# Row-wise softmax in the last attention of a four-layer graph network: near scores kept, tiles turned by TensorE

**Profile.** The page is one execution under the profiler, slowest core; times in us unless marked ns, Lnnn a source line. Parts: engine busy times, 40 slices in busy tenths (PEclk is TensorE's granted clock), DMA queues, the critical chain, the costliest instruction groups (busy, mean ns, idle before and its releaser), DMA issues.

```text
span 3274.0 us, 48101 instructions
## 1 busy us (share of the span) xinstructions
PE 2679.2 (82%) x15179; PEld 2000.2 (61%) x15300; DVE 1875.1 (57%) x5359; ACT 1365.2 (42%) x2633; POOL 690.7 (21%) x554
## 2 busy tenths in 40 slices
PE   1577898989889798879989888978979898897757
PEld 1465667675666667566766657666766757674433
DVE  4445656565666666566666656666565656564332
ACT  1233454534444453544445453444445344442322
POOL 0213122221212221221212222121222223120110
PEclk9889999999999898999989998999989999997867
DMA  3000101111010101101010110101010110101010
GB/s 117 1 7 7 37 17 34 26 28 27 14 41 20 37 17 34 27 13 41 14 37 17 34 27 23 31 15 37 17 41 19 34 27 8 39 14 30 18 35 17
DMA packets 73391, 88.31 MB, mean 27 GB/s; under 512 B 15616, under 2 KB 47360, under 8 KB 73088
## 3 DMA queue, kind: packets, MB, share of 16 engines
q1 hardware_dynamic: 73088, 84.60, 9.7%
HBM read 25.30 MB, written 8.39 MB: 10 GB/s over the span
## 4 chain that ended last, share of the span: by engine, by line
issue 49%; PE 24%; POOL 13%; DVE 7%; ACT 3%; SPq 1%; DMA 1%; POOLq 0%; DVEq 0%; another core or an unknown queue 0%; ACTq 0%
PE a_bank L815 8%; POOL xp L552 5%; PE c_bank L420 3%; PE a_bank L420 2%; PE c_bank L1030 2%; POOL bp L578 1%; POOL bp L557 1%; POOL o_x L573 1%; POOL y_x L589 1%; PE c_bank L951 1%; POOL b_norm_t L545 1%; PE c_bank L1008 1%; POOL o_x L563 1%; SPq L504 1%; ACT b_tile L681 1%
## 5 line engine op out<-in xcount | busy, mean ns | idle before, releaser
L815 PE MATMUL a_bank<-whx,xp 128*128 128x259 f32 x2048 | 537.5, 409 | 61.9 <-DVE wh L1230 28.1
L1325 DVE CUSTOM_DVE_ANT_0 c_bank<-mask_n,c_bank 128x512 f32<-128x512 bf16 x512 | 352.1, 698 | 409.5 <-PE c_bank L951 406.8
L552 POOL TENSOR_TENSOR xp<-xp,mask_t 128x512 f32<-128x512 f32 x256 | 293.2, 1162 | 1320.9 <-DVE xp L1207 1320.9
L815 PEld LDWEIGHTS a_bank<-whx,xp 128*128 128x128 f32 x2048 | 401.8, 203 | 153.8 <-DVE wh L1230 32.9
L734 ACT ACTIVATE yp<-c_bank 128x512 f32<-128x512 f32 x512 | 298.1, 594 | 399.8 <-PE c_bank L967 204.6
L951 PE MATMUL c_bank<-ks,qs 96*128 96x512 f32 x512 | 267.6, 541 | 117.8 <-DMA ks<-qk_part 103.1
L420 PE MATMUL a_bank<-wo_hi,a_fr 128*128 128x258 f32 x1024 | 253.2, 327 | 47.7 <-DVE a_fr L1168 42.1
L965 PE MATMUL c_bank<-qs,ks 98*128 98x512 f32 x512 | 254.4, 508 | 30.2 <-DMA qs<-negm 11.9
L981 PE MATMUL c_bank<-yp,ones 128*32 128x512 f32 x1024 | 260.8, 607 | 4.7 <-issue 4.7
L982 PE MATMUL c_bank<-yp,y_v 128*32 128x512 f32 x1024 | 260.9, 607 | 0.0
L951 PEld LDWEIGHTS c_bank<-ks,qs 96*128 96x128 f32 x512 | 101.1, 206 | 236.4 <-DMA ks<-qk_part 84.7
(11 more groups left out here) (215 smaller groups left out, 5441.9 us busy)
## 6 DMA issues: line engine op xcount, KB each, us to landing
qs<-qk_part SPq DMA_DIRECT2D x384, 64.0 KB, 2.0
ks<-qk_part SPq DMA_DIRECT2D x384, 64.0 KB, 2.0
x_in<-in_x_dram SPq DMA_DIRECT2D x16, 512.0 KB, 3.8
b_tile<-in_x_dram SPq DMA_DIRECT2D x16, 512.0 KB, 3.8
out_dram<-y_x SPq DMA_DIRECT2D x16, 512.0 KB, 2.9
qs<-negm SPq DMA_DIRECT2D x256, 2.0 KB
whx<-in_w_heads_dram SPq DMA_DIRECT2D x2, 512.0 KB, 4.3
yp<-in_adj_dram SPq DMA_DIRECT2D x1, 1024.0 KB, 8.3
```

Of the source, the lines that this page charges most:

```text
L552: pool.tensor_tensor(xp[:, n % XRING, :], xp[:, n % XRING, :], mask_t[:, j, :], ALU.add)\
L815: last = pe.matmul(bank_at("a", "pv", h, i)[:, 0:D + 3], t, whx[:, j, h, 0:D + 3], start=(j == 0), stop=(j == NI - 1))
L1325: dve.tensor_tensor_reduce(tile[:, :], mask_n[:, i, :], tile[:, :], 1.0, LOWEST, ALU.add, ALU.max, max_t[:, (h // 2) % 2, (h % 2) * NI + i ...
```

**Old kernel.**

| what | value |
|---|---|
| time, median of 3 runs | 3280.78 us (3280.47 to 3280.88) |
| profiled execution: its own time, and its span | 3275.81 us, 3274.0 us |
| TensorE matmul busy | 2679.2 us (82%) |
| VectorE busy | 1875.1 us (57%) |
| ScalarE busy | 1365.2 us (42%) |
| from 250 to 2900 us: matmul busy, granted clock | 2290.34 of 2650 us, 0.94 |
| exponentials of the far scores (L734, ScalarE) | 512 of 594 ns |
| near maxima (L1325, VectorE) | 512 of 698 ns, and 512 reads of 142 ns |
| chain that ended last: "issue", PE, POOL | 49%, 24%, 13% |

**Computes.**

```python
q = split_heads(h @ Wq.T + bq)
k = split_heads(h @ Wk.T + bk)
v = split_heads(h @ Wv.T + bv)
scores = jnp.einsum('bhqd,bhkd->bhqk', q, k) * scale
mask = (adj == 0)[None, None, :, :]
scores = jnp.where(mask, -jnp.inf, scores)
attn = jax.nn.softmax(scores, axis=-1)
out = jnp.einsum('bhqk,bhkd->bhqd', attn, v)
out = out.transpose(0, 2, 1, 3).reshape(b, n, D_MODEL)
return out @ Wo.T + bo
```

**Change tried.** For a group of 4 heads, two row tiles are one block. Near scores come straight from the queries' and keys' parts, in three matmuls of contraction 32 a head, with two heads' matmuls alternating on different partitions (row groups) and banks. VectorE's masked reduction now stores the negated masked scores with their minimum; ScalarE takes the exponential in place, with the row sum accumulated; TensorE transposes the tile in quarters; ScalarE copies the result; values are multiplied with 256 columns, four heads in four column groups. The far scores, the mask matmul, the product with ones and the stacking transfers are gone. The order of the engines' steps (RUNS) is new, and some steps of a chain are placed a turn ahead (AHEAD). The two rows of chain b's `rows` steps change places.

```diff
-            def c_near(b, h, i):
-                slot = h % QRING
-                pe.wait_ge(*emptied("c", b, "near", h, i))
-                if i == 0:
-                    pe.wait_ge(*stacked(b, h))
-                pe.matmul(bank_at("c", "near", h, i)[:, :], qs[0:3 * DH, slot, i * P:(i + 1) * P], ks[0:3 * DH, slot, :],
-                          start=True, stop=True).then_inc(full("c", "near", h, i), 1)
...
-            def c_far(b, h, k):
...
-                pe.matmul(bank_at("c", "far", h, k)[:, :], ks[0:3 * DH + 2, slot, k * P:(k + 1) * P],
-                          qs[0:3 * DH + 2, slot, :], start=True, stop=False)
-                pe.matmul(bank_at("c", "far", h, k)[:, :], ident_b[:, :], mask_t[:, k, :], start=False, stop=True)\
...
-                    pe.matmul(into[q_sum, :], ones[:, :], probs, start=(k == 0), stop=(k == NI - 1))
-                    last = pe.matmul(into[q, :], y_v[:, k, h * DH:(h + 1) * DH], probs, start=(k == 0), stop=(k == NI - 1))
...
+            def c_near(b, k, pair, r):
+                for w in (0, 1):
+                    pe.wait_ge(*emptied("c", b, "near", k, pair, r, w))
...
+                for q, kk in ((0, 2), (0, 3), (1, 2)):
+                    for w in (0, 1):
+                        rows_of = slice(DH * (2 * pair + w), DH * (2 * pair + w + 1))
+                        last = pe.matmul(bank_at("c", "near", k, pair, r, w)[:, :], qk_part[rows_of, q, i * P:(i + 1) * P],
+                                         qk_part[rows_of, kk, :], start=(q == 0 and kk == 2), stop=(q == 1))
...
+            def c_across(b, k, half, h):
...
+                for j in (0, 1):
+                    for r in (0, 1):
+                        at = (2 * half + j) * P
+                        last = pe.transpose(bank_at("c", "across", k, half, h)[:, (2 * j + r) * P:(2 * j + r + 1) * P],
+                                            y_p[:, m + 2 * r, at:at + P], ident[:, :])
...
+            def c_pv(b, k, half):
...
+                for j in (0, 1):
+                    for h in range(G):
+
+                        d = (g * G + h) * DH
+                        last = pe.matmul(into[DH * h:DH * (h + 1), :], y_v[:, 2 * half + j, d:d + DH],
+                                         y_pt[:, h, 2 * j * P:2 * (j + 1) * P], start=(half == 0 and j == 0),
+                                         stop=(half == 1 and j == 1))
...
-                dve.tensor_tensor_reduce(tile[:, :], mask_n[:, i, :], tile[:, :], 1.0, LOWEST, ALU.add, ALU.max,
-                                         max_t[:, (h // 2) % 2, (h % 2) * NI + i:(h % 2) * NI + i + 1])\
+                dve.tensor_tensor_reduce(y_p[:, m, :], mask_n[:, 2 * (k % 2) + r, :], bank_at("c", "near", k, pair, r, w)[:, :],
+                                         -SCALE, -LOWEST, ALU.add, ALU.min, y_negmax[:, k, m:m + 1])\
...
+                act.activation(y_p[:, m, :], y_p[:, m, :], ACT.Exp, bias=y_negmax[:, k, m:m + 1], scale=-1.0,
+                               accum_out=y_sums[:, g, 2 * (k % 2) + r, h:h + 1]).then_inc(S["c_prob"], 1)
...
+                act.activation(y_pt[:, h, :], bank_at("c", "across", k, half, h)[:, :], ACT.Copy).then_inc(S["c_crossed"], 1)
...
+AHEAD = {
+    "pe": {"a": 0, "b": 1, "c": 0},
+    "dve": {"a": 2, "b": 1, "c": 2},
+    "act": {"a": 3, "b": 4, "c": 5},
+    "pool": {"a": 5, "b": 7, "c": 2},
+    "sp": {"a": 1, "b": 1, "c": 1},
+}
...
             def b_rows(b):
+                pe.wait_ge(*emptied("b", b, "rows", "brow"))
+                pe.wait_ge(*after("b_small", b, 6))
+                broadcast("b", lambda i: BT["b"][:, i, 0:1], ("rows", "brow"))
                 pe.wait_ge(*emptied("b", b, "rows", "arow"))
-                pe.wait_ge(*after("b_small", b, 6))
                 broadcast("b", lambda i: BT["a"][:, i, 0:1], ("rows", "arow"))
-                pe.wait_ge(*emptied("b", b, "rows", "brow"))
-                broadcast("b", lambda i: BT["b"][:, i, 0:1], ("rows", "brow"))
```

More of the change, by code:

```diff
@@ L121, in qk @@
         return out
[L123 to L130, removed]
-        return out
[L133 to L138, removed]
@@ L140, in c_steps, with near, across @@
-    PAIRS = NG * G // 2
-    s += qk(0) + stack(0) + stack(1) + stack(2) + stack(3)
+    def near(k, pair):
+        out = []
+        for r in range(2):
+            n = 4 * pair + 2 * r
+            out += [("pe", "near", (k, pair, r))]
+            for m in (n, n + 1):
+                out += [("dve", "near_max", (k, m)), ("act", "prob", (k, m))]
+        return out
+    def across(k, half, h):
+        return [("pe", "across", (k, half, h)), ("act", "crossed", (k, half, h))]
+    BLOCKS = 2 * NG
@@ L142, in c_steps @@
+    s += qk(0)
     for p in range(2):
         s += [("pe", "v", (p,)), ("act", "v_copy", (p,))]
[L144 to L160, removed]
+    s += near(0, 0) + near(0, 1)
@@ L161, in c_steps @@
+    for k in range(BLOCKS):
+        for half in range(2):
+            for h in range(G):
+                s += across(k, half, h)
+                if half and h % 2 and k + 1 < BLOCKS:
+                    s += near(k + 1, h // 2)
+            s += [("pe", "pv", (k, half))]
+        if k % 2 == 0 and k // 2 + 1 < NG:
+            s += qk(k // 2 + 1)
+        if k % 2:
+            g = k // 2
+            s += [("dve", "recip", (g,)), ("pe", "recip_rows", (g,)), ("dve", "weigh", (g,))]
     for p in range(2):
@@ L172, in c_steps @@
     return s + [("sp", "store", ())]
-RUNS = {
[6 rows of a table removed]
-    "dve": [1, 0, 1, 1, 1, 1, 0, 1, 0, 2, 1, 2, 0, 3, 8, 1, 0, 2, 1, 0, 1, 0, 1, 1, 0, 1, 1, 0, 1, 2, 1, 0, 2,
[4 rows of a table removed]
-    "act": [2, 0, 1, 1, 1, 2, 3, 1, 1, 0, 2, 2, 1, 0, 1, 3, 1, 0, 5, 0, 1, 1, 2, 0, 2, 0, 1, 1, 0, 6, 0, 1, 0,
[3 rows of a table removed]
-    "pool": [1, 0, 2, 0, 4, 0, 8, 1, 0, 2, 2, 0, 2, 2, 0, 4, 0, 1, 0, 5],
+AHEAD = {
[5 more added lines that the diff above has]
+}
+RUNS = {
[5 rows of a table added]
+    "dve": [0, 1, 2, 0, 3, 1, 0, 1, 1, 2, 0, 4, 0, 1, 2, 0, 1, 2, 0, 3, 0, 1, 0, 4, 1, 0, 3, 0, 2, 3, 0, 1, 0,
[3 rows of a table added]
+    "act": [0, 0, 2, 0, 1, 1, 2, 0, 3, 0, 1, 0, 3, 0, 1, 1, 0, 7, 1, 1, 2, 4, 0, 6, 0, 1, 0, 3, 0, 5, 0, 1, 1,
[3 rows of a table added]
+    "pool": [0, 1, 0, 2, 1, 0, 6, 4, 0, 2, 0, 1, 2, 1, 2, 1, 5, 0, 4, 2],
+    "sp": [0, 1, 0, 1, 0, 1],
 }
 def engine_order(chains, engine):
-    left = {c: [(c,) + step for step in steps if step[0] == engine] for c, steps in chains.items()}
+    left = {c: [] for c in chains}
+    for c, steps in chains.items():
+        own, n = [step for step in steps if step[0] == engine], AHEAD[engine][c]
+        left[c] = [(c, 0) + step for step in own[n:]] + [(c, 1) + step for step in own[:n]]
     order = []
@@ L202, in engine_order @@
         left[c] = left[c][count:]
-    return order + left["c"] + left["b"] + left["a"]
+    return order + sorted(left["c"] + left["b"] + left["a"], key=lambda step: step[1])
 def gnn_stack_kernel(nc, x, adj, adj_t, w_heads, a_heads, w_out, a_out, w1, b1, w2, b2, gamma, beta,
@@ L215, in gnn_stack_kernel @@
     NG = HEADS2 // G
-    PAIRS = HEADS2 // 2
+    BLOCKS = 2 * NG
     SCALE = float(DH) ** -0.5
@@ L320, in gnn_stack_kernel @@
         full_sem = {c: [sem(f"{c}_bank{i}_full") for i in range(n)] for c, n in BANKS.items()}
-        s_stack = [sem(f"c_stack_slot{i}_filled") for i in range(QRING)]
-        STACKED = 6 * 16
         def after(name, b, n):
@@ L342, in b_bank_of @@
             if step in ("rows", "l1_rows"):
-                return [(0, (step, "arow")), (1, (step, "brow"))]
+                return [(0, (step, "brow")), (1, (step, "arow"))]
             return [(None, (step,) + args)]
         def c_bank_of(step, args):
-            if step == "far_pv":
-                return [(2, ("far_out", args[0]))] if args[1] == 0 else []
+            if step == "near":
+                return [(None, (step,) + args + (w,)) for w in (0, 1)]
+            if step == "pv":
+                return [(2, ("ctx", args[0] // 2))] if args[0] % 2 == 0 and args[1] == 0 else []
             return [(None, (step,) + args)]
@@ L367, in gnn_stack_kernel, with near_tile, cross_tile @@
             USE[chain_], TOTAL[chain_] = uses(chain_, bank_of_)
-        def far_tile(h, k):
-            return (h // 2) * 2 * NI + 2 * k + h % 2
+        def near_tile(k, pair, r, w):
+            return k * 2 * G + 4 * pair + 2 * r + w
+        def cross_tile(k, half, h):
+            return (2 * k + half) * G + h
         def wh2_count(h, i):
@@ L388, in gnn_stack_kernel @@
             "c": {"turn": lambda n, c: ("c_lo", 2 * n + c + 1), "qk": lambda g, t: ("c_qk_lo", 2 * g + t + 1),
-                  "v": lambda p: ("c_v", p + 1), "near": lambda h, i: ("c_near_max", h * NI + i + 1),
-                  "max_turn": lambda p: ("c_max_lo", p + 1), "far": lambda h, k: ("c_far_prob", far_tile(h, k) + 1),
-                  "far_out": lambda p: ("c_far_out", p + 1), "sum_turn": lambda g: ("c_frecip", 2 * g + 2),
```

(179 more changed lines are left out.)

48 lines of the change are left out of this document (15 added, 33 removed), and 24 rows, old and new, of the table RUNS.

**Predicted.** The prediction took TensorE to bound the kernel: 3281 less 145 (work), 103 (transfers' waits) and 65 (early norm), plus 40 (new waits), gives 3008 us. It predicted 3000 us, with a range of 2880 to 3150 us.

**Outcome.** Faster: a run takes 8.9% less time than it did.

The changed kernel takes 2988.95 us, the median of four runs (2984.64 to 2990.18), beside 3280.62 us for the kernel before: a ratio of 0.9109, with a 95% interval of 0.9093 to 0.9124. It is 292 us faster. Its profiled execution took 2987.89 us and shows a span of 2986.0 us, against 3275.81 and 3274.0 us.

A forecast was written before the change was run, and what follows sets the result against it.

The forecast's parts named there:

- That TensorE bounds the kernel: In the steady part a turn takes about 188 us and TensorE is busy about 87% of it; VectorE and ScalarE have room.
- Work, 145 us: TensorE's attention work falls from 38.7 to 30 us a graph, almost 9 us less, near 145 us in 16 graphs.
- the near term: Near scores in the changed attention: 48 slots of about 0.22 us, 10.6 us a graph, if two row groups overlap.
- the values at 3.5 us: Value matmuls in the changed attention: 16 groups of 256 columns at about 0.22 us each, 3.5 us a graph.
- The transposes: The 128 new transposes of the changed attention: 32 times about 0.5 us, 16 us a graph.
- Row groups side by side: Near matmuls of two heads stand in different row groups and were assumed to run side by side, as column groups do.
- The named way to a slower kernel: Row groups run one after the other (170 us) and copies lie open (304 us): about 3440 us; chance of slower 0.06.
- Its second part: ScalarE's 19 us of copies a graph lie open on the chain through two banks, 304 us.
- Transfers, 103 us: The stacking transfers go, and with them 103 us of TensorE's waits.
- The early norm, 65 us: Starting the next graph's norm in the turn before gives back about half of TensorE's 133 us wait for it: 65 us.
- New waits, 40 us: ScalarE gets 32 more copies a graph and VectorE's and ScalarE's steps stand before every turn: 40 us of new waits.

**Why the prediction was right, and where it was not.**

The forecast was 3000 us, from 3281 less 145 for smaller TensorE work, less 103 for the transfers' waits, less 65 for a norm started early, plus 40 of new waits. Measured were 2989 us. The main cause of the 292 us is the wait of TensorE for the transfers that stacked queries and keys: with them alone left out of the old kernel it took 3130 us instead of 3280, which is 150 us, half of the gain. So half of the cause is shown by a run. The other half, 141 us, lies between that kernel and the changed one, where the attention's TensorE work falls from 45.1 to 38.4 us a turn, idle time from 18.5 to 13.2, and other groups rise by 3.8.

- **That TensorE bounds the kernel** held, though not one for one. With 6.6 us a turn of transposes added to the changed kernel, a turn grew by 3.4 us; with 10.7 us of near-score work added, by 9.2 us. ScalarE's 247 us more of work did not show as a bound.
- **Work, 145 us.** The direction was right, and the difference came out near by luck, as errors offset each other. Counted were 38.7 us before and 30 us after, a turn (8.6 us, or 138 us in 16 graphs; 145 came from rounding it up); the trace shows 46.3 and 38.4, a difference of 7.9 us, near 126 us in 16 graphs. Before, near and far matmuls cost more than in the one stretch that was read (for the group of values and sums its rows give 0.41 us, where 0.43 was used). After, the near term was mis-sized at 10.6 us (14.2 measured, six matmuls in 0.89 us, not 0.66), and the values at 3.5 us (8.1 measured): plain float32 matmuls stand twice in the trace, and only one of the two was counted for the new values. The transposes were put at 16 us and took 14.9. Since added work counted for half to nine tenths, the 7.9 us are worth some 65 to 110 us by that estimate, not 145. About 2 us a turn of other work came on top of the attention's, which the forecast did not have.
- **Row groups side by side** was right: with both heads forced on one row group the kernel took 3150 us, 161 us more. The named way to a slower kernel began with just this and priced it at 170 us, which was near; it would still not have made the kernel slower than 3281 us by itself. Its second part, 304 us of the new copies lying open, did not come: all of TensorE's waits for these copies add to 21 us over the span.
- **Transfers, 103 us.** The mechanism was right, the size too small, as only the idle time was counted. After the 5.01 us wait the granted clock was 0.51 for 5.8 us, so each turn lost about 3 us more, at the lower clock. Measured: 150 us. Of the 146 us between the profiled executions of the two kernels, 104 us are TensorE's idle time and 41 us its busy time (2679.2 against 2638.1).
- **The early norm, 65 us.** This step failed. It took half of the 133 us that TensorE waited for x_in, the next graph's norm, as given back (31.6 of them are the first graph's, which no order saves). In the old kernel, moving the norm alone to the turn before made it 19 us slower (3299 us): TensorE then waited up to 6.7 us for chain b's score rows instead of up to 7.4 us for x_in. What ended the wait was not what caused it. In the changed kernel too, TensorE waits at the turn's start, now for chain c's norm (y_h) and for chain b: x_in and y_h together went from 154 us to 112 us over the span, and with the steps of chain b that are waited for in the same place, four steady turns show 8.9 us a turn before and 7.3 after. That is some 26 us in 16 graphs and not 65, and comes with a whole new order.
- **New waits, 40 us.** Near in size, by luck, as the waits stand elsewhere than it was reasoned. The attention's own waits stayed small: without the transfers' they were 50 us before, and are 62 us after (13.8 before the transposes, 41.0 before near scores, 6.9 before the values). But the waits for a_h, by which VectorE finishes chain a's features and frees their bank, rose from 42 to 94 us. The forecast had no term for waits of chain a that the new order took away: in four steady turns two of them (for a_fr and for wh, steps of VectorE) stood at 15.5 us together before and at 0.6 after.

How the second half of the gain is split between less work and the new order stays open: no run changed the order alone in the changed kernel, and the old order cannot be laid over the new steps. The runs with added work bear only on its size. So the forecast of 3000 us is near 2989 in part by luck: the transfers' term was 47 us too small, and the terms for work and norm too large.

**What to carry to other kernels.**

A wait of the bounding engine can cost more than its length (here 5 us of wait and 3 us behind it, at the lower clock): read the granted clock behind the wait and add half of the stretch at the lower one. The step that ends a wait at the seam of a software pipeline can be only the last of several, as here; moving it alone brought nothing, so look at what would end the wait next. Before counting matmuls by their columns, count how often one matmul of the program stands in the trace (here twice for plain float32), and read the price from several stretches.

**What was not expected of the hardware.**

- Six matmuls of contraction 32 on two row groups took 0.89 us in alternation and 0.90 us as three and three. So the second group's matmuls did not wait for the first group's three.
- Even on one row group six took 1.58 us, where six times 0.21 us would be 1.28. And eight matmuls of another product that follow such a group take 1.94 us from start to start, against 1.75 us in the same product where no such group stands ahead. So the small matmuls cost some 0.25 to 0.3 us for their group and 0.19 us in the next. Their single records show where: on one row group the second starts 0.34 us after the first, the next ones 0.23 us apart, and the following product 0.31 us after the last. The Trainium skill ("TensorEngine Tiling (Array Packing)", Key Properties) says that a change of the tiling mode drains the engine; these gaps fit with that, but no run here took the drain away.
